# x, base weights and LoRA matrices loaded as bf16 by converting transfers of GpSimd's queue

## The diff under test

The 64 loads of x, the 128 of base weights and the 8 of LoRA matrices leave the ring and SyncE's queue. GpSimd's queue issues them with a bf16 destination, straight into `xn`, `wbuf` and `ab`, with at most six in flight (`NC = 6`, one semaphore each); ScalarE's casts are gone. In the steady part quarter t of base tile i + 1 is issued just ahead of residual add t of tile i. The ring keeps masks, W and the router matrix. The residual loads move from SyncE's queue to ScalarE's, one after each store. The squares get four buffers for two (`NQ = 4`). In the start stage steps of the statistics move by one or two pairs; TensorE no longer waits for the constants at its start; `mask_red(0)` moves to t = 3, `mask_sum(0)` and `texp_evac(0)` behind the stage; ScalarE applies the first silus a block later. The scratch area of the software queue's descriptors is 1024 for 256.

```diff
-    nc = bass.Bass("TRN2", target_bir_lowering=False, dynamic_dma_scratch_size=256)
+    nc = bass.Bass("TRN2", target_bir_lowering=False, dynamic_dma_scratch_size=1024)
...
-    sqb = [xres[0][:].bitcast(BF16), xres[1][:].bitcast(BF16)]
+    sqb = [xres[0][:].bitcast(BF16), xres[1][:].bitcast(BF16),
+           gbuf[:, 3 * TB:4 * TB].bitcast(BF16), gbuf[:, 7 * TB:8 * TB].bitcast(BF16)]
...
+    def cast_done(eng, *key):
+        eng.wait_ge(cast_ld[cpos[key] % NC], 16 * (cpos[key] // NC + 1))
...
     def sync_program(eng):
...
+        eng.dma_start(out=ring[0][:, 0:512], in_=d_rp).then_inc(ring_ld[0], 16)
+        cast_done(eng, "x", 3, 6)
+        for i in range(NN):
             for q in range(4):
                 load_m(i, q)
             for q in range(4):
                 load_w(i, q)
...
     def tensor_program(eng):
...
-        eng.wait_ge(init, 64)
...
-                if j == 4:
+                if j == 5:
                     bcast_mean(t - 1)
...
     def vector_program(eng):
...
         def tree_wb(i, q):
-            eng.wait_ge(ring_us[slot("wb", i, q)], emptied("wb", i, q))
+            cast_done(eng, "wb", i, q)
             tree(wbuf[phase_y(i) % 3], q, wred[:])
...
-                if j == 5:
+                if j == 6:
                     fin_rstd(t - 1)
-                if j == 6:
                     fin_logits(t - 1)
-                if j == 9:
+                if j == 8:
                     fin_alpha(t - 1)
                 if j == 11:
                     fin_zw(t - 1)
-                if 12 <= j < 15:
-                    y_evac(j - 12, t - 1)
-            if t == 2:
-                for q in range(4):
-                    mask_red(0, q)
-            if t == 3:
-                texp_evac(0)
+                if j >= 13:
+                    y_evac(j - 13, t - 1)
+                if t == 3 and j >= 12:
+                    mask_red(0, j - 12)
+        texp_evac(0)
...
     def scalar_program(eng):
...
             for t in range(NT):
-                if NU <= i < NN - 1:
-                    cast_wb(i + 1, t)
                 store(i, t)
...
     def gpsimd_program(eng):
...
+        def turn(n):
+            if n >= NC:
+                eng.wait_ge(cast_ld[n % NC], 16 * (n // NC))
...
+        def load_x(t, j):
+            n = cpos["x", t, j]
+            turn(n)
+            o = (t * NK + 2 * j) * TB
+            eng.dma_start(out=xn[:, o:o + 1024], in_=d_xa[t, j]).then_inc(cast_ld[n % NC], 16)
+
+        def load_wb(i, q):
+            n = cpos["wb", i, q]
+            turn(n)
+            if i == NU:
+                eng.wait_ge(s_cl, 4)
+            elif i > NU:
+                eng.wait_ge(s_cl, 4 * (i - 1))
+            eng.dma_start(out=wbuf[phase_y(i) % 3][:, quarter(q)], in_=d_wbp[i][:, quarter(q)]
+                          ).then_inc(cast_ld[n % NC], 16)
...
         for i in range(NU, NN):
             for t in range(NT):
                 scale_g(i, t)
             for t in range(NT):
+                if i + 1 < NN:
+                    load_wb(i + 1, t)
                 add_res(i, t)
```

More of the change, by code:

```diff
@@ L26 @@
 LZC = 40
+NC = 6
+NQ = 4
 NF = 21
@@ L33, in ring_positions, with put, cast_positions @@
 def ring_positions():
+    n = {("rp",): 0}
+    def put(*key):
+        n[key] = len(n)
+    for i in range(NN):
+        for q in range(4):
+            put("m", i, q)
+        for q in range(4):
+            put("w", i, q)
+    return n
+def cast_positions():
     n = {}
@@ L50, in ring_positions @@
                 put("a", a)
-            put("rp")
         if q == 2:
@@ L54, in ring_positions @@
                 put("b", a)
-    for t in (1, 2):
+    for t in (1, 2, 3):
         for j in range(NP):
             put("x", t, j)
-    for q in range(4):
[L59 to L68, removed]
     for i in range(NU, NN):
@@ L71, in ring_positions @@
             put("wb", i, q)
-            put("m", i, q)
-        for q in range(4):
-            put("w", i, q)
     return n
 def build_program():
-    nc = bass.Bass("TRN2", target_bir_lowering=False, dynamic_dma_scratch_size=256)
+    nc = bass.Bass("TRN2", target_bir_lowering=False, dynamic_dma_scratch_size=1024)
     d_xa = nc.dram_tensor("xa", [NT, NP, 128, 1024], F32, kind="ExternalInput").ap()
@@ L176, in build_program @@
     S = lambda name: E(nc.semaphore(name))
-    init = S("consts_landed")
+    init_s = S("selection_consts_landed")
+    init_c = S("consts_landed")
     ring_ld = [S(f"ring{j}_landed") for j in range(NR)]
+    cast_ld = [S(f"cast{j}_landed") for j in range(NC)]
     ring_us = [S(f"ring{j}_consumed") for j in range(NR)]
@@ L215, in build_program @@
     pos = ring_positions()
+    cpos = cast_positions()
     def slot(*key):
@@ L269, in room @@
                 eng.wait_ge(ring_us[n % NR], n // NR)
[L271 to L280, removed]
         def load_w(i, q):
@@ L292, in load_m @@
                           ).then_inc(ring_ld[n % NR], 16)
[L294 to L338, removed]
+        eng.dma_start(out=ring[0][:, 0:512], in_=d_rp).then_inc(ring_ld[0], 16)
+        cast_done(eng, "x", 3, 6)
+        for i in range(NN):
             for q in range(4):
                 load_m(i, q)
-            for t in range(3):
-                load_res(i - 1, t)
@@ L343, in sync_program @@
             for q in range(4):
                 load_w(i, q)
[L345 to L358, removed]
@@ L359, in sync_program, with ring_used @@
-        load_res(NN - 1, 3)
     def tensor_program(eng):
-        def cast_done(*key):
+        def ring_used(*key):
             eng.wait_ge(ring_us[slot(*key)], emptied(*key))
         def y_pair(t, j):
-            cast_done("x", t, j)
+            cast_done(eng, "x", t, j)
             for kc in (2 * j, 2 * j + 1):
@@ L372, in y_pair @@
                     if t == 0 and kc % 8 == 0:
-                        cast_done("wb", i, kc // 8)
+                        cast_done(eng, "wb", i, kc // 8)
                     if kc == 0 and g >= 6:
@@ L390, in sq_pair @@
             eng.wait_ge(sq_d, n + 1)
-            eng.matmul(stat[:], lq, sqb[n % 2][:, 0:512], start=False, stop=False)
-            eng.matmul(stat[:], lq, sqb[n % 2][:, 512:1024], start=False, stop=j == NP - 1
+            eng.matmul(stat[:], lq, sqb[n % NQ][:, 0:512], start=False, stop=False)
+            eng.matmul(stat[:], lq, sqb[n % NQ][:, 512:1024], start=False, stop=j == NP - 1
                        ).then_inc(sq_mm, 1)
@@ L436, in mask_sum @@
             for q in range(4):
-                cast_done("m", i, q)
+                ring_used("m", i, q)
             eng.matmul(misc[:, 0:128], bdiag, pooled[:], start=True, stop=True
@@ L447, in s_chunks @@
                 if t == 0 and kc % 8 == 0:
-                    cast_done("w", i, kc // 8)
+                    ring_used("w", i, kc // 8)
                 mm = eng.matmul(pb[g % 6][:], w[:, kc * 128:(kc + 1) * 128], xq(t, kc),
@@ L472, in tensor_program @@
                 for a in range(4):
-                    cast_done("a", a)
+                    cast_done(eng, "a", a)
                 for kc in range(NK):
@@ L480, in tensor_program @@
                 eng.wait_ge(lz_d, 9)
+                eng.wait_ge(init_c, 32)
                 for h in range(4):
@@ L490, in tensor_program @@
                 for a in range(4):
-                    cast_done("b", a)
+                    cast_done(eng, "b", a)
                 for h in range(2):
@@ L535, in tensor_program @@
                     lora_start(t - 1)
-                if j == 14 and t == 3:
-                    mask_sum(0)
                 if j == 15:
@@ L544, in tensor_program @@
         sq_pair(3, 15)
+        mask_sum(0)
         s_chunks(0, 0, 0, 10)
@@ L682, in square @@
             n = NP * t + j
-            eng.wait_ge(ring_us[slot("x", t, j)], emptied("x", t, j))
-            if n >= 2:
-                eng.wait_ge(sq_mm, n - 1)
+            cast_done(eng, "x", t, j)
+            if n >= NQ:
+                eng.wait_ge(sq_mm, n - NQ + 1)
             v = xn[:, (t * NK + 2 * j) * TB:(t * NK + 2 * j + 2) * TB]
-            eng.tensor_tensor(sqb[n % 2][:, 0:1024], v, v, ALU.mult).then_inc(sq_d, 1)
+            eng.tensor_tensor(sqb[n % NQ][:, 0:1024], v, v, ALU.mult).then_inc(sq_d, 1)
         T = misc[:].rearrange("p (c w) -> p c w", w=128)
@@ L817, in vector_program @@
         steps["sg"] = 0
-        eng.wait_ge(init, 64)
+        eng.wait_ge(init_s, 32)
         eng.tensor_copy(actf, acti[:]).then_inc(sel_d, 1)
@@ L905, in vector_program @@
                 if j == 3:
+                    if t == 1:
+                        eng.wait_ge(init_c, 32)
                     fin_mean(t - 1)
-                if j == 5:
+                if j == 6:
                     fin_rstd(t - 1)
-                if j == 6:
                     fin_logits(t - 1)
-                if j == 9:
+                if j == 8:
                     fin_alpha(t - 1)
@@ L952, in vector_program @@
         sums_evac(sum_s(2), wms[:, 2:3])
```

(98 more changed lines are left out.)

## The computation

```python
xn = layernorm(x)                                   # x: 16384 x 4096, no affine part
wm = W * (block_sum_32x32(mask) > 0)                # W, mask: 4096 x 4096
s  = xn @ wm.T
y  = xn @ W_base.T + b_base
z  = einsum('th,erh->ter', xn, lora_A[active])      # 4 active experts, rank 8
alpha = softmax(log(prior[active] + 1e-12) + xn @ router_W[active].T + router_b[active])
y += einsum('ter,eor,te->to', z, lora_B[active], 2.0 * alpha)
out = x + s * silu(y)
```

## The kernel as it stood

| | |
|---|---|
| time, median of 3 | 2033.52 us |
| profiled execution, its own time | 2032.99 us |
| span of its slowest core (cores 2020.3 to 2031.3) | 2031.3 us |
| granted TensorE clock, both dies | 0.976, 0.975 |
| PE busy | 1913.8 us (94%) |
| DVE busy | 1312.2 us (65%) |
| ACT busy | 314.8 us (15%) |
| POOL busy | 349.3 us (17%) |
| DMA, HBM read and written | 273.21 MB, 33.55 MB |

### One profiled run, no edit

One profiled execution on the slowest core, in us unless ns is written; L12 is line 12 of the kernel. 1 busy time (PEld: TensorE's weight loads), 2 busy tenths in 40 slices (PEclk: granted clock), 3 DMA queues, 4 the chain that ended last, 5 costly groups with the idle time before them and its releaser, 6 DMA issues.

```text
span 2031.3 us, 27593 instructions; the slowest of 8 cores (2020.3 to 2031.3 us)
## 1 busy us (share of the span) xinstructions
PE 1913.8 (94%) x8828; PEld 858.5 (42%) x8828; DVE 1312.2 (65%) x2126; ACT 314.8 (15%) x352; POOL 349.3 (17%) x263
## 2 busy tenths in 40 slices
PE   3777788699999999999999999999999999999998
PEld 1333233244444444444444444444444444444443
DVE  3444366666767676666677667666667666776664
ACT  4443310011111111111111111111111111111110
POOL 0000011212121111211112111121112111121121
PEclk8788899799999999999999999999999999999999
DMA  8833633654444555444444455445444444554440
GB/s 234 254 130 140 207 99 124 196 152 150 143 139 139 161 167 156 150 154 155 141 140 142 131 161 166 156 156 156 151 139 147 133 139 155 166 157 155 156 152 30
DMA packets 103390, 308.58 MB, mean 152 GB/s; under 512 B 11728, under 2 KB 11984, under 8 KB 103248
## 3 DMA queue, kind: packets, MB, share of 16 engines
q1 hardware_dynamic: 84240, 272.93, 43.6%
q10 hardware_dynamic: 19008, 33.88, 4.4%
HBM read 273.21 MB, written 33.55 MB: 151 GB/s over the span
## 4 chain that ended last, share of the span: by engine, by line
PE 88%; DMA 5%; DVE 3%; issue 2%; ACT 1%; POOL 0%; DVEq 0%; SPq 0%; POOLq 0%; ACTq 0%
PE pb L449 41%; PE pb L462 39%; PE pb L376 4%; DMA ring<-wbp 2%; PE pb L420 1%; PE pb L385 1%; DMA ring<-xa 1%; DMA out<-xres 1%; PE pb L391 1%; PE pb L392 1%; ACT xn L998 0%; DMA xres<-xa 0%; DMA ring<-ap_ 0%; DVE sb L605 0%; DMA ring<-wp 0%
## 5 line engine op out<-in xcount | busy, mean ns | idle before, releaser
L449 PE MATMUL pb<-xn,wbuf 128*128 128x512 bf16 x4096 | 896.7, 380 | 3.3 <-DVE wbuf L679 3.3
L462 PE MATMUL pb<-xn,wbuf 128*128 128x512 bf16 x3712 | 826.4, 381 | 5.6 <-ACT wbuf L1007 5.6
L449 PEld LDWEIGHTS pb<-xn,wbuf 128*128 128x128 bf16 x4096 | 399.1, 98 | 483.1 <-issue 11.1
L462 PEld LDWEIGHTS pb<-xn,wbuf 128*128 128x128 bf16 x3712 | 362.1, 98 | 441.8 <-issue 14.6
L605 DVE TENSOR_TENSOR sb<-wbuf 128x512 f32<-128x512 bf16 x256 | 230.4, 900 | 160.1 <-ACT wbuf L1007 119.5
L1099 POOL TENSOR_TENSOR xres<-xres,gbuf 128x512 f32<-128x512 f32 x128 | 190.6, 1489 | 789.2 <-DVE gbuf L806 782.8
L1093 POOL TENSOR_TENSOR gbuf<-gbuf,rbc 128x512 f32<-128x512 f32 x128 | 155.3, 1215 | 889.3 <-ACT gbuf L1026 889.3
L1007 ACT CAST wbuf<-ring 128x1024 bf16<-128x1024 f32 x128 | 133.3, 1041 | 667.9 <-POOL xres L1099 371.5
L1026 ACT ACTIVATE gbuf<-gbuf,cf_sb 128x512 f32<-128x512 f32 x128 | 92.3, 722 | 857.6 <-DVE gbuf L792 857.5
L608 DVE TENSOR_TENSOR sb<-sb 128x256 f32<-128x256 f32 x256 | 158.9, 621 | 27.4 <-DVE sb L605 1.0
L679 DVE TENSOR_TENSOR wbuf<-ring,texp 128x1024 bf16<-128x1024 f32 x128 | 156.7, 1227 | 6.2 <-DMA ring<-wp 5.9
(11 more groups left out here) (97 smaller groups left out, 449.7 us busy)
## 6 DMA issues: line engine op xcount, KB each, us to landing
ring<-wbp SPq DMA_DIRECT2D x128, 512.0 KB, 4.6
ring<-mkp SPq DMA_DIRECT2D x128, 512.0 KB, 4.8
ring<-wp SPq DMA_DIRECT2D x128, 512.0 KB, 4.9
ring<-xa SPq DMA_DIRECT2D x64, 512.0 KB, 5.5
xres<-xa SPq DMA_DIRECT2D x128, 256.0 KB, 4.1
out<-xres ACTq DMA_DIRECT2D x128, 256.0 KB, 2.9
ring<-ap_ SPq DMA_DIRECT2D x4, 512.0 KB, 6.7
ring<-bp SPq DMA_DIRECT2D x4, 512.0 KB, 6.4
```

Of the source, the lines that this page charges most:

```text
L449: mm = eng.matmul(pb[g % 6][:], w[:, kc * 128:(kc + 1) * 128], xq(t, kc), start=kc == 0, stop=kc == NK - 1)
L462: eng.matmul(pb[g % 6][:], w[:, kc * 128:(kc + 1) * 128], xq(t, kc), start=kc == 0, stop=False)
```

## Expected

TensorE, busy at nine tenths or more from the tenth slice on, left gains only ahead of it. 2033 - 70 (start) + 95 (stalls) = 2058 us, leaned to 2050; range 1960 to 2120 us.

## On the chip

The kernel now needs 3.3% more time.

The changed kernel takes 2104.92 us (median of 4 runs, 2092.47 to 2127.6) where the kernel before takes 2033.03 us (4 runs): the ratio is 1.033, 95% interval 1.0285 to 1.0381. The profiled execution's slowest core spans 2105.8 us. It is core 4; core 7 of the same execution spans 2059.5 us.

What follows compares the result with a forecast made beforehand.

Steps and rivals of the forecast that it cites:

- L: Steady part: time of one converting transfer of a base quarter on GpSimd's queue, estimated at 5.2 us; a plain one took 4.5.
- The strongest rival: Steady part: a transfer takes at most 3.8 us, stall 0.6 us or nothing, about 1970 us; faster had 0.43.
- The stall per tile: Steady tiles: TensorE waits for the next base tile's mask sum, 3.4 us for each of 28 tiles, 95 us.
- The start: First 268 us, x arriving and three base tiles multiplied: shrinks by 60 to 80 us, to some 200.
- The lean: Whole kernel: forecast lowered from 2058 to 2050 us because the converting transfer writes half the bytes.

## Looking back

### Why the prediction was right, and what it got too small

The forecast was slower, 2050 us in a range of 1960 to 2120; the kernel takes 2104.92 us, 3.3% above the 2033.03 us before. The direction and its mechanism were right, the size of the loss was not. The direction was close to a toss-up when it was called: 0.52 for slower, 0.43 for faster. What decided it was the time of one transfer, called L. The strongest rival, L of at most 3.8 us and a time of about 1970 us, fell: L was 5.3 to 6.1 us on the eight cores.

**The main cause of the slowdown** is where GpSimd issues the last two quarters of the next base tile. Quarter 3 is issued only after a residual add, which follows an eviction, which follows VectorE's tree sum of quarter 2, which waits for quarter 2's own transfer. Two whole transfers of 6 us stand in series where two casts of 1.04 us stood before, and TensorE waits for the weights in each of 28 tiles, 83.4 us in all on the slowest core; with the waits for the mask sum and the split behind them and the slower matmuls the loss there is 156.1 us. Issuing quarter 3 one step earlier, right behind quarter 2, with nothing else changed, took the kernel from 2105 to 1966 us (its faster runs to 1955), and TensorE waits for no base weights any more. That the transfers convert and that GpSimd issues them (0.57 us each) is no cause by itself: the same transfers issued ahead of all adds leave the steady part at 1609.5 us, for 1609.3 before the change.

**The stall per tile** was forecast as 2L - 7.0 us: two transfers in series, less the 7.0 us that lay between the end of that chain without them and the point where TensorE wanted it. With L = 5.2 us that is 3.4 us, 95 us in all. The formula held, and the L put into it is the step that failed. In the timeline L is 6.27 us for quarter 2 and 5.95 for quarter 3 on the slowest core, so by the same formula the stall is 5.2 us and the loss 146 us; measured are 156.1 us, or 5.6 a tile. Both transfers of the chain count, so each 0.1 us of L is 5.6 us of the kernel. The estimate for L began from the 4.5 us of a plain transfer of the same source bytes and added 0.7, but left out what goes out beside it: the change puts a residual load on ScalarE's queue directly behind each store, half a microsecond after the quarter. With residual loads of 16 columns instead of 512 L fell by 0.9 us on the slowest core of each run, by 0.7 on the mean of the eight, to 5.1 to 5.2 us, which is the forecast's L; two cores at full or nearly full clock then lost 3.5 and 3.6 us a tile, for the 3.4 forecast. So the residual load that goes out beside the quarter is what was missing in L, by this one run. What the rest of L is made of was not tested. That kernel still took 2074 us, and its last two cores ran at a clock of 0.97. The cores also differ: in one execution L is 6.1 us on core 4 and 5.3 us on core 7, and their spans are 2105.8 and 2059.5 us. The time is that of the slowest, so a stall that hangs on a transfer is to be priced at the slowest core's transfer.

The Trainium skill, page "DMA: Bandwidth & Descriptors", section "Anatomy of one DMA — SWDGE (gpsimd) path", gives 2.0 us plus the bytes over 436 GB/s. By its figures an estimate for 512 KB is 3.2 us. The traces differ: no median of a full quarter in the steady part of the changed kernel was under 5 us, and the measurement decides. With 256 KB read in place of 512 a quarter still took 4.7 us, so here both the fixed part (an estimate of about 3 us by that line) and the slope (1.4 us for 256 KB) are larger.

**The clock** was left out of the forecast. Behind a long wait TensorE's matmuls run at the lower of the two levels for a while, though not behind every one. Eight matmuls take 1.89 us at the higher level (first line: with the small residual loads, after a wait of 1.95 us) and 3.57 us at the lower (second line: the changed kernel, after a wait of 3.80 us).

```profile
1028.96 1.89 PE L401 MATMUL pb<-xn,wbuf 128*128 128x512 bf16 x8 [1.95 <-DMA wbuf<-wbp]
```

```profile
1001.94 3.57 PE L401 MATMUL pb<-xn,wbuf 128*128 128x512 bf16 x8 [3.80 <-DMA wbuf<-wbp]
```

From S(3) on the granted clock of the slowest core is 0.97 for 1.00, and the same 7551 matmuls are busy for 1653.4 us for 1603.5. These 50 us don't add in full to the stall of 2L - 7.0: the slow matmuls run while the tree, the mask sum and the split behind quarter 3 are still on their way, which TensorE would have waited for anyway. By the formula only some 10 of the 156 us are left for the clock and all else; no run took the clock's part by itself, and with the small residual loads two cores with the same L, one at 0.97 and one at 1.00, lost 4.5 and 3.5 us a tile. The Trainium skill, page "TensorE: Matmul & The Clock Gate", section "Part 1: The HAM clock gate", says that an idle TensorE falls to 1.2 GHz and ramps up again under work; by that rule, the trace agrees, 3.57 us being near twice 1.89.

**The start** was forecast to win 70 us. It wins 64.2 us up to the first masked product, S(0), and 81.6 us up to S(3), where the steady part begins; the 17.4 us in between were not in the forecast. Of these, 6.4 us are shorter matmul time at a clock of 0.95 for 0.88, and the rest was not taken apart. The forecast laid the start to the ring and ScalarE's casts, which gate the loads, and named the square buffers without a price. In the kernel that issues all quarters early, going back from four buffers for the squares to two makes the stage 36 us longer (S(0) at 238.6 for 202.3 us): more than half of the gain hangs on these buffers. With two, VectorE waits 77.6 us for TensorE to free one, for 31.4 us with four, and TensorE waits 22.3 us for VectorE's squares, statistics and evictions, for 2.8 us. Three transfers in flight for six cost 13 us (one run each). The share of the dropped casts themselves was not measured.

**The lean** from 2058 to 2050 us, for converting transfers write half the bytes, has nothing behind it. On the page before, the plain load queue's 272.93 MB take 43.6% of the span of 16 engines, 3.2 us per MB; after, GpSimd's 52.44 MB as bf16, which are 104.9 MB read, take 17.5%: 3.5 us per MB read, 7.0 per MB written. The plain queue of the same execution takes 3.4 us per MB (134.50 MB, 22.0%). In time on the transfer engines a converting transfer costs what its source costs.

```profile
q1 hardware_dynamic: 37008, 134.50, 22.0%
q0 software_dynamic: 28800, 52.44, 17.5%
```

So the sum is 2033 - 82 + 156 = 2107 us, where the forecast had 2033 - 70 + 95 = 2058. The start's error and the loss's have opposite signs, so they cancel by 12 us, and the lean added 8 us to the miss.

### What to carry to other kernels

When a load takes over from "already staged, only cast", ask what its issue stands behind in its queue, and count how many such transfers lie in series between two points of the critical engine: the loss is that number times the transfer less the slack, in every iteration. If a queue is shared with computing, issue loads as early as their buffer is free, ahead of the work that waits for other engines; here one line, moved by one add, turned 3.3% slower into 3.3% faster. A shorter start can hide such a loss, so cut the two traces at the stage borders before reading totals.

### What the runs showed of the hardware

- A converting transfer of 512 KB of f32 to 256 KB of bf16 on GpSimd's queue took 5.1 to 6.4 us in the steady part, median of quarter 2 or 3 by core, and 3.6 to 4.8 us at half the size; GpSimd spends 0.57 us on each issue.
- Six such transfers in flight, with the other loads, filled the 16 transfer engines (share 1.03 to 1.05 over the first 150 us), three did not (0.86).
- A TensorE that stalls 2 to 5 us a tile comes back at the lower clock after some of the waits and not after others: after one of 3.12 us the eight matmuls took 1.89 us, after one of 2.03 us they took 2.93. What decides was not tested.

```profile
1431.52 1.89 PE L401 MATMUL pb<-xn,wbuf 128*128 128x512 bf16 x8 [3.12 <-DMA wbuf<-wbp]
...
1552.44 2.93 PE L401 MATMUL pb<-xn,wbuf 128*128 128x512 bf16 x8 [2.03 <-DMA wbuf<-wbp]
```

- With the small residual loads cores 6 and 7 lost 4.8 and 4.5 us a tile at a clock of 0.97, where cores 0 and 1 lost 3.5 and 3.6 us at 1.00 and 0.99, with L from 5.0 to 5.2 us on all four. So a core with the same waits can pay 1 us a tile more, and the clock is the difference that the trace shows. Two cores at a lower clock (0.975 for 0.99) also stand in a run with quarter 3 issued earlier, where the profiled execution shows next to no waits: they end some 25 us after the others. Why one pair is hit and not the other stays open.
